# Routing of a two-layer macaron block in four groups of eight tiles, with fixed regions for the experts

## What was changed

A mixture's routing is done in four groups of eight tiles. Each expert owns a fixed region of 4096 rows, and running counts carry from group to group, so a group's slots do not depend on later groups. Each group's 16 scatters wait for that group's slots only. Normalising, turning, logits, choice and placing of group g are interleaved with the shared expert's chunks on all engines. After the last group a table of the 72 tiles' addresses and experts is laid out, and SyncE reads each tile's address into a register before its load. A region buffer takes 29 fills of 585 KB instead of 8; of the two buffers' 58 fills 16 are issued early and 42 beside attention, three in each of 14 units.

```diff
+GROUPS = B
+GT = NT // GROUPS
+REGION = B * T
+FILLS = -(-(E * REGION + P) // (FILL * P))
+class Regions:
+    EARLY = 15
+    def fill(self, sp, j, m):
+        sp.dma_start(self.parts[j][:, ds(m, 1), :].rearrange("p a n -> p (a n)"),
+                     self.k.filler[:, :, :].rearrange("p r f -> p (r f)")).then_inc(self.k.filled, 16)
+    def fill_early(self, sp):
+        for m in range(self.EARLY):
+            self.fill(sp, 0, m)
+        self.fill(sp, 1, FILLS - 1)
+    def fill_beside(self, sp, step):
+        self.fill(sp, 0, step + self.EARLY)
+        for c in range(2):
+            self.fill(sp, 1, step * 2 + c)
...
@@ attention, SyncE, once for each unit
                 put_maxima(i, n, 1)
+                if exists(i, n + 2):
+                    k.regions.fill_beside(sp, u)
                 if exists(i, n + 1):
                     put_maxima(i, n + 1, 0)
...
@@ routed_stage, SyncE
+            sp.wait_ge(r["table_ready"], 1)
             sp.wait_ge(scattered, 16 * CHOICES * NT)
             def load(n, j):
                 if within(n):
+                    row = nc.values_load(
+                        m["address"][0:1, ds(n, 1)], engines=[mybir.EngineType.SP], min_val=0, max_val=E * REGION,
...
-                    sp.dma_start(rows[j][:, :], slots[ds(n * P, P), :]).then_inc(loaded[j], 16)
+                    sp.dma_start(rows[j][:, :], slots[ds(row, P), :]).then_inc(loaded[j], 16)
...
@@ routed_stage, VectorE: the order
+            norm(0)
...
+            shift(0)
+            norm(1)
+            first_choice(0)
+            second_choice(0)
+            hide(0, 0)
+            hide(0, 1)
+            place_rows(0)
+            for g in range(1, GROUPS):
+                n = 2 * g - 1
+                hide(n - 1, 2)
+                part(n - 1)
+                hide(n, 0)
+                if g + 1 < GROUPS:
+                    norm(g + 1)
+                add(n - 1)
+                shift(g)
+                hide(n, 1)
+                first_choice(g)
+                hide(n, 2)
+                second_choice(g)
+                hide(n + 1, 0)
+                add(n)
+                place_rows(g)
+                hide(n + 1, 1)
+                part(n)
+            n = CHUNKS - 1
+            hide(n - 1, 2)
+            part(n - 1)
+            lay_table()
+            hide(n, 0)
+            add(n - 1)
+            hide(n, 1)
+            hide(n, 2)
+            part(n)
+            add(n)
...
@@ routed_stage, TensorE: the order
+            turn_rows(0)
+            logits(0)
+            turn_rows(1)
             pe.wait_ge(s["added"], nth(0))
+            for n in range(CHUNKS):
+                g = (n + 1) // 2
+                up(n, 0)
+                if n:
+                    down(n - 1)
+                if n % 2 and g < GROUPS:
+                    logits(g)
+                elif n and n % 2 == 0:
+                    count(g)
+                    if g + 1 < GROUPS:
+                        turn_rows(g + 1)
+                up(n, 1)
+                up(n, 2)
+                if n == 0:
+                    count(0)
+            down(CHUNKS - 1)
...
@@ routed_stage, ScalarE: the order
+            copy_turned(0)
+            exponents(0)
+            copy_turned(1)
+            copy_rows(0)
+            for h in range(Q):
+                silu_of(0, h)
+            for g in range(1, GROUPS):
+                n = 2 * g - 1
+                upper(n - 1)
+                silu_of(n, 0)
+                exponents(g)
+                silu_of(n, 1)
+                silu_of(n, 2)
+                silu_of(n + 1, 0)
+                if g + 1 < GROUPS:
+                    copy_turned(g + 1)
+                copy_rows(g)
+                silu_of(n + 1, 1)
+                upper(n)
+                silu_of(n + 1, 2)
...
@@ routed_stage, POOL
-            pool.wait_ge(k.filled, k.fills)
-            for c in range(CHOICES):
-                pool.wait_ge(r["rows_ready"], c + 1)
-                if c:
-                    pool.wait_ge(r["copied"], CHUNKS)
-                for n in range(NT):
+            pool.wait_ge(k.filled, FILLED)
+            for g in range(GROUPS):
+                for c in range(CHOICES):
+                    pool.wait_ge(r["slots_ready"], g * CHOICES + c + 1)
+                    if c:
+                        pool.wait_ge(r["copied"], g + 1)
+                    for n in range(g * GT, (g + 1) * GT):
                         pool.indirect_dma_start(...).then_inc(scattered, 16)
```

More of the change, by code:

```diff
@@ L129, in recycle_stage @@
     nc = k.nc
-    numbers = sorted(sem.num for sem in k.used)
+    runs = []
+    for number in sorted(sem.num for sem in k.used):
+        if runs and number == runs[-1][-1] + 1:
+            runs[-1].append(number)
+        else:
+            runs.append([number])
     with nc.Block() as block:
@@ L133, in _ @@
         def _(sp):
-            sp.sem_clear(range(numbers[0], numbers[-1] + 1))
-    assert numbers == list(range(numbers[0], numbers[-1] + 1)), numbers
+            for run in runs:
+                sp.sem_clear(range(run[0], run[-1] + 1))
     for sem in k.used:
@@ L187, in load_beside @@
         sp.dma_start(dst, src).then_inc(weights_in, 16)
[L188 to L191, removed]
+    if buffers:
+        k.regions = Regions(k)
+        k.regions.fill_early(sp)
     sp.wait_ge(weights_in, 16 * len(weights))
@@ L981, in moe_constants, with __init__ @@
     }
-CONSTANTS = {"rank": [P, NT, E], "before": [P, P], "ones": [P, P], "runs": [P, E, NT], "tile_starts": [P, E, NT],
+CONSTANTS = {"rank": [P, NT, E], "before": [P, P], "ones": [P, P], "runs": [P, E, GT + 1], "regions": [P, E, 1], "tile_starts": [P, E, NT],
              "slot_tile": [P, SLOT_TILES, E], "target": [P, CHOICES, NT]}
-FILLED = 16 * SLOT_TILES // FILL
+class Regions:
+    EARLY = 15
+    def __init__(self, k):
+        self.k = k
+        self.rows = [k.nc.dram_tensor(f"regions{j}", (FILLS * FILL * P, ROW), F32).ap() for j in range(2)]
+        self.parts = [rows.rearrange("(p m r) f -> p m (r f)", p=P, r=FILL) for rows in self.rows]
+    def fill(self, sp, j, m):
[5 more added lines that the diff above has]
+        self.fill(sp, 1, FILLS - 1)
+    STEPS = FILLS - EARLY
+    def fill_beside(self, sp, step):
+        self.fill(sp, 0, step + self.EARLY)
+        for c in range(2):
+            self.fill(sp, 1, step * 2 + c)
+FILLED = 16 * 2 * FILLS
+assert 2 * Regions.STEPS == FILLS - 1
 def routed_stage(k, w, m, slots, results, split, scattered):
@@ L1005, in routed_stage @@
     with ExitStack() as ctx:
[L1006 to L1010, removed]
+        t = {n: k.sb(n, [P, GT, E], ctx=ctx) for n in "shifted prob rest hot hot1 hot2 place_in".split()}
+        t.update({n: k.sb(n, [P, GT, 1], ctx=ctx) for n in "one two place inv slot1 slot2".split()})
+        counts, up_to = (k.sb(n, [P, E, GT + 1], ctx=ctx) for n in ("counts", "up_to"))
+        over = k.sb("over", [P, E, NT], ctx=ctx)
+        found, tiles, tiles_to = (k.sb(n, [P, E, 1], ctx=ctx) for n in ("found", "tiles", "tiles_to"))
+        passed_by, passed_tiles = (k.sb(n, [P, SLOT_TILES, E], ctx=ctx) for n in ("passed_by", "passed_tiles"))
+        expert, first, place = (k.sb(n, [P, SLOT_TILES, 1], ctx=ctx) for n in ("expert", "first", "place_of"))
         sh_silu = [k.sb(f"sh_silu{j}", [P, CH], ctx=ctx) for j in range(2)]
@@ L1072, in hide, with add @@
                                   ALU.mult).then_inc(s["hidden_done"], 1)
-            def add(n, c):
+            def add(n):
                 dve.wait_ge(s["down_done"], nth(n + 1))
[L1076 to L1083, removed]
@@ L1093, in _, with part @@
-            link(dve.reciprocal(t["two"][:, :, :], t["one"][:, :, :]))
-            link(dve.tensor_tensor(t["prob"][:, :, :], t["prob"][:, :, :], wide(t["two"][:, :, :]), ALU.mult))
+                tokens = k.x[:, chunk_tiles(n), :]
+                dve.scalar_tensor_tensor(tokens, sh_down_ps[n % 2], 0.5, tokens, ALU.mult, ALU.add).then_inc(s["added"], 1)
+            def part(e):
+                if split:
+                    dve.wait_ge(r["upper_ready"], e + 1)
+                    for name in ("gate", "up"):
+                        last = dve.tensor_tensor(w[name][:, e, :].bitcast(F32R), w[name][:, e, :],
+                                                 k.upper[name][:, e, :].bitcast(F32), ALU.subtract)
+                    last.then_inc(r["parted"], 1)
@@ new lines, in norm, with shift @@
+            def norm(g):
+                for c in range(g * 2, g * 2 + 2):
+                    for j in range(c * TC, (c + 1) * TC):
+                        last = dve.tensor_scalar(m["rows"][0][:, j, 0:D], k.x[:, j, :], k.mean[:, j:j + 1],
+                                                 k.rstd[:, j:j + 1], ALU.subtract, ALU.mult)
+                    last.then_inc(r["xn_ready"], 1)
+            def shift(g):
+                dve.wait_ge(r["logits_ready"], g + 1)
+                link(dve.reduce_max(t["one"][:, :, :], logits_ps, AX.X))
```

(147 more changed lines are left out.)

62 lines of the change are left out of this document (28 added, 34 removed).

## What the kernel has to compute

```python
x = x + 0.5 * _L0_ffn_ref(_layernorm(x), ...)          # token mixing
x = x + _L0_attn_ref(_layernorm(x), ...)               # attention, 16 heads of 8
x = x + 0.5 * _L0_ffn_ref(_layernorm(x), ...)          # token mixing
x = x + 0.5 * _L1_ffn_ref(_layernorm(x), ...)          # mixture 1
x = x + _L1_attn_ref(_layernorm(x), ...)               # linear recurrence
x = x + 0.5 * _L1_ffn_ref(_layernorm(x), ...)          # mixture 2

def _L1_ffn_ref(x, gate_w, expert_gate, expert_up, expert_down, shared_gate, shared_up, shared_down):
    xf = x.reshape(-1, H)                               # 4096 x 128
    shared = _ffn(xf, shared_gate, shared_up, shared_down)
    probs = softmax(xf @ gate_w.T)                      # 8 experts
    topw, topi = top_k(probs, 2)
    topw = topw / (topw.sum(-1, keepdims=True) + 1e-20)
    comb = zeros((T, E)).at[arange(T)[:, None], topi].add(topw)
    # sum over the experts e of _ffn(xf, e) * comb[:, e]; _ffn is silu(x @ gw.T) * (x @ uw.T) @ dw.T, 352 wide
    return shared + routed
```

## Where the time went without the edit

| | before |
|---|---|
| median of 3 runs | 1635.24 us (1632.47 to 1635.45) |
| the profiled execution's own time | 1635.16 us |
| its span | 1633.4 us |
| TensorE busy (matmuls) | 1413.8 us, 87% |
| VectorE busy | 1085.0 us, 66% |
| ScalarE busy | 893.8 us, 55% |
| POOL busy | 342.3 us, 21% |
| mean granted clock of TensorE | 0.917 |
| DMA, mean over the span | 85.33 MB, 52 GB/s |

### One profiled run, no edit

One profiled execution on the slowest core, in us unless ns is written; L12 is line 12 of the kernel. 1 busy time (PEld: TensorE's weight loads), 2 busy tenths in 40 slices (PEclk: granted clock), 3 DMA queues, 4 the chain that ended last, 5 costly groups with the idle time before them and its releaser, 6 DMA issues. The chain is left out here.

```text
span 1633.4 us, 28910 instructions
## 1 busy us (share of the span) xinstructions
PE 1413.8 (87%) x8120; PEld 759.1 (46%) x8121; DVE 1085.0 (66%) x1904; ACT 893.8 (55%) x1989; POOL 342.3 (21%) x343
## 2 busy tenths in 40 slices
PE   4778999999999999999999677949996587769991
PEld 3431333333333333333332465639995374469991
DVE  4879788888888888888883485415553765235552
ACT  5430677777777777777778653315453532135550
POOL 2240000000000000000000012754443205734444
PEclk9885999999999999999999786979998678979996
DMA  7623011111001111110100000122221201122215
GB/s 229 254 77 94 19 38 38 37 36 36 16 21 36 37 37 37 36 30 14 30 19 1 1 1 17 53 58 62 59 61 48 76 1 40 53 62 60 60 52 158
DMA packets 65985, 85.33 MB, mean 52 GB/s; under 512 B 13794, under 2 KB 54120, under 8 KB 63232
## 3 DMA queue, kind: packets, MB, share of 16 engines
q1 hardware_dynamic: 57216, 67.59, 14.2%
q0 software_dynamic: 8704, 16.93, 3.1%
HBM read 51.68 MB, written 33.57 MB: 52 GB/s over the span
## 5 line engine op out<-in xcount | busy, mean ns | idle before, releaser
L816 DVE TENSOR_REDUCE attend_maxima<-attend_s 128x1 f32<-128x1024 f32 x512 | 603.1, 1220 | 100.1 <-PE attend_s L724 99.1
L890 ACT ACTIVATE attend_weights<-attend_st 128x512 f32<-128x512 f32 x992 | 538.4, 594 | 227.7 <-PE attend_st L740 227.7
L740 PE MATMUL attend_st<-mix_q,mix_k 74*128 74x512 bf16 x992 | 309.8, 387 | 0.3 <-ACT attend_weights L890 0.3
L724 PE MATMUL attend_s<-mix_k,mix_q 72*128 72x512 bf16 x1024 | 281.5, 396 | 12.8 <-SPq L63 7.9
L750 PE MATMUL attend_pv<-attend_weights,attend_v 128*32 128x512 f32 x2048 | 274.5, 608 | 0.6 <-ACT attend_weights L890 0.6
L740 PEld LDWEIGHTS attend_st<-mix_q,mix_k 74*128 74x128 bf16 x992 | 77.5, 97 | 311.1 <-ACT attend_weights L890 280.2
L1362 POOL DMA_INDIRECT results<-moe_y,moe_index x144 | 141.5, 983 | 186.4 <-DVE moe_y L1178 180.2
L724 PEld LDWEIGHTS attend_s<-mix_k,mix_q 72*128 72x128 bf16 x1024 | 98.1, 99 | 154.6 <-DVE attend_maxima L816 31.7
L1161 DVE TENSOR_TENSOR moe_hidden<-moe_silu,moe_up 128x352 f32<-128x352 f32 x144 | 75.1, 521 | 124.8 <-ACT moe_silu L1329 117.0
L705 POOL COPY attend_v<-mix_values 128x256 f32 (+1 forms) x16 | 6.4, 400 | 699.7 <-PE attend_pv L750 697.4
L1329 ACT ACTIVATE moe_silu<-moe_gate 128x352 f32<-128x352 f32 x144 | 66.8, 464 | 149.9 <-PE moe_up L1262 149.9
(11 more groups left out here) (219 smaller groups left out, 1931.7 us busy)
## 6 DMA issues: line engine op xcount, KB each, us to landing
mix_q<-query_parts SPq DMA_DIRECT2D x96, 192.0 KB
slots<-filler SPq DMA_DIRECT2D x16, 585.0 KB, 15.9
moe_rows<-slots SPq DMA_DIRECT2D x144, 65.0 KB, 1.8
mix_k<-key_parts SPq DMA_DIRECT2D x96, 48.0 KB
recur_both<-results SPq DMA_DIRECT2D x4, 1024.0 KB, 9.6
output_both<-results SPq DMA_DIRECT2D x4, 1024.0 KB, 9.6
query_parts<-mix_q_parts SPq DMA_DIRECT2D x24, 128.0 KB, 2.3
results<-moe_y,moe_index POOLq DMA_INDIRECT x144
```

Of the source, the lines that this page charges most:

```text
L724: last = pe.matmul(s1_ps[m % 2][:, j * CH:(j + 1) * CH], q1[n % 2][:, half, r, t * P:(t + 1) * P], k1[n % 2][:, j * CH:(j + 1) * CH], star ...
L740: pe.matmul(bank, k2[n % 2][:, kt * P:(kt + 1) * P], q2[n % 2][:, half, r, :], start=True, stop=True).then_inc(s["st_full"], 1)
L816: dve.reduce_max(maxima[n % 2][:, half, m % G, m // G:m // G + 1], s1_ps[m % 2][:, :], AX.X)\
L890: act.activation(weights[kt % 2][:, r, :], score_bank(i, n, m * 4 + r)[0], ACT.Exp, scale=SCALE)\
```

## Timing with the edit

The kernel now needs 1.7% less time.

The changed kernel takes 1606.9 us (median of 4 runs, 1605.32 to 1609.15) against 1635.01 us: a ratio of 0.9832, 95% interval 0.9815 to 0.9849. It is 28 us faster; the spans of the two profiled executions differ by 26.1 us.

The account below looks back on a forecast made before the run. Each mixture was taken as bound by routing, 64 serial POOL scatters, then experts. Scatters starting about 14 us earlier, less POOL idling near 3 us in two gaps, gave some 9 us per mixture, 18 in two: 1617 us, range 1603 to 1633.

Parts of the forecast that it names:

- The scatters bound the stage: Both mixtures: a serial chain of routing, 64 POOL scatters (82.7 us in the first), then experts; shared expert hidden under the scatters.
- The first group's slots: Stage head: a quarter of 21.3 us, about 8 choosing and placing, about 8 for interposed work; some 22 us against 36.6.
- The groups would come every 23.5 us: Later groups: cadence about 23.5 us against 20.7 of scattering; POOL idles near 3 us in two of three gaps.
- the 18 of the forecast: Whole kernel: last scatter ends some 9 us earlier per mixture; two mixtures give about 18 us, so 1617 us.
- Turning (the transposes of the normalised rows) and logits: TensorE, each next group: turning and logits take 5.3 us of the cadence of about 23.5 us.
- VectorE's routing would leave 2 to 3 us per group uncovered: Each next group: the part of its routing that VectorE does not hide adds 2 to 3 us to the cadence.
- the two shared chunks: Shared expert between groups: the next group's slots need two chunks of 512 tokens, 7.83 us each, 15.7 us together.
- Reading the address costs perhaps 1 us: Experts' loads: reading each tile's address into a register costs perhaps 1 us once; experts' order and number stay.
- The fills moved beside attention: Attention: the 42 moved fills, three per unit, meet idle DMA engines.
- The strongest way to the other side: Interleaved VectorE routing and Exp/Silu switching stretch groups to 30 us, scatters span 111 us: about 1663 us; slower chance 0.12.

## Review

### Why the forecast had the direction and the mechanism, and 10 us too little gain

The main cause of the 28 us: in both kernels a mixture's experts start when POOL has issued its 64 scatters, one at a time at about 1.28 us, and the last has landed, after which the rows are loaded back from DRAM. Before, the first scatter waited for the routing of all 32 tiles, 36.6 us into the stage; after, for that of eight tiles, 23.7 us into it. POOL then never waits again, so the whole 13 us reach the end of the stage, 13.1 us in the first mixture and 12.7 in the second. This was shown by moving that start alone: with the first group's scatters held back until the second group's slots were known, and nothing else changed, the first scatter came 15.9 us later, the stage grew by 15.8 us, and the kernel took 1644.1 us. With the fixed regions but routing all tiles at once it took 1633.6 us, no faster than before (ratio 0.9998, interval 0.9988 to 1.0007).

Point by point:

- *The scatters bound the stage, and the shared expert is hidden under them.* So it was. In the first mixture TensorE stood idle for 22.0 us before the experts in the kernel before and 8.5 us in the changed one, each time waiting for rows to come back from DRAM.
- *The first group's slots would take some 22 us instead of 36.6, an earlier start by 14 us.* They took 23.7 us, an earlier start by 12.9 us. The total was good to 2 us, in part because two errors met: the first group's logits arrived 8.5 us into the stage and not 5.3, as its normalising, turning and logits follow one another instead of overlapping with those of other tiles, and the rest took 15.2 us and not 16.
- *The groups would come every 23.5 us, against 20.7 us of scattering, so that POOL would idle near 3 us in two of three gaps and only 9 us of the 14 would remain.* This is the step that failed. (That only two gaps were counted was right: group 2's normalising and turning lie ahead of the first slots, and the first gap is short.) The groups came 17.4, 21.0 and 20.8 us apart, POOL took 20.4 to 20.7 us for each, and the first short gap gave a lead of 4.1 us that was still 3.4 us at the last group. No gap arose. In a kernel whose groups were slowed by idle work on VectorE to 23.4 us, what was forecast did happen: POOL idled 3 us in two gaps, the first mixture's stage was 116.0 us instead of 109.5, and the kernel took 1623.9 us. So the mechanism held, and the size of the cadence was off by 2.6 us. Even in that kernel the gain was 11 us and not the 18 of the forecast, whose other terms were a little too kind. For the first mixture of the changed kernel the account is: 9 us forecast; 1.7 less, as the start came 12.9 us earlier and not 14.6; 0.7 less for reading the address; 5.6 more for two gaps of 2.8 that did not arise; and 0.9 more, as the 64 scatters took 81.8 us and not 82.7. That makes 13.1.
- *Why the cadence was mis-sized.* Turning (the transposes of the normalised rows) and logits were put down at 5.3 us per group, a quarter of the 21.3 us that all 32 tiles took at the head of the stage. That stretch ran at the lower of TensorE's two clocks. The view by windows of the kernel before has the row (start and end, length in us; busy us and number of instructions of PE, which is TensorE, of its weight loads, of VectorE, ScalarE and POOL; the granted clock, here 0.50; the DMA share and GB/s):

```profile
969.70:991.00 21.30, 20.14 (x97) 19.78 (x98) 8.48 (x35) 6.06 (x9) 0.00 (x0) 0.50 0.00 1
```

  In the changed kernel only the first two groups' turning and the first logits fall into such a stretch; the rest stands between dense matmuls of the shared expert. The windows of the first group's turning and logits and of one steady group, and TensorE's timeline for the same work at either clock:

```profile
970.70:978.20 7.50, 5.78 (x24) 4.92 (x24) 1.45 (x8) 2.48 (x3) 0.00 (x0) 0.50 0.00 0
1028.20:1049.20 21.00, 19.58 (x104) 12.61 (x103) 13.74 (x44) 11.03 (x17) 16.12 (x17) 1.00 0.17 55
```

```profile
970.93 1.11 PE L1291 MATMUL moe_turn<-ident,mix_moe_rows 128*128 128x128 f32 x4 [7.47 <-DVE mix_moe_rows L1138]
...
974.60 3.58 PE L1298 MATMUL moe_ht<-w_router,mix_moe_xt 128*128 128x8 f32 x16 [0.69 <-ACT mix_moe_xt L1412]
...
1028.29 0.33 PE L1304 MATMUL moe_ht<-moe_hot,w_before 128*128 128x64 f32 x2
...
1028.69 0.61 PE L1291 MATMUL moe_turn<-ident,mix_moe_rows 128*128 128x128 f32 x4
1030.07 0.63 PE L1291 MATMUL moe_turn<-ident,mix_moe_rows 128*128 128x128 f32 x4 [0.78 <-ACT mix_moe_xt L1412]
1030.54 1.02 PE L1313 MATMUL moe_gate<-mix_moe_xt,w_gate 128*128 128x512 f32 x2
...
1038.42 1.85 PE L1298 MATMUL moe_ht<-w_router,mix_moe_xt 128*128 128x8 f32 x16
1040.13 1.10 PE L1313 MATMUL moe_gate<-mix_moe_xt,w_gate 128*128 128x512 f32 x2
...
1046.40 2.94 PE L1323 MATMUL moe_down<-w_down,moe_sh_hidden 128*128 128x128 f32 x24 [0.64 <-DVE moe_sh_hidden L1119]
1049.18 0.33 PE L1304 MATMUL moe_ht<-moe_hot,w_before 128*128 128x64 f32 x2
```

  Four transposes take 1.11 us at a granted clock of 0.50 (1.2 GHz) and 0.61 us at 1.00 (2.4 GHz), and a group's logits 3.58 and 1.85 us. These two levels are the ones that the Trainium skill's page "TensorE: Matmul & The Clock Gate" (Part 1: The HAM clock gate) gives, and the trace agrees: 0.50 and 1.00 of 2.4 GHz. From the first turning at 1028.69 to the next matmul at 1030.54 it is 1.85 us, and the logits take 1.71 us to the next matmul at 1040.13: 3.6 us per group, not 5.3.
- *VectorE's routing would leave 2 to 3 us per group uncovered.* In the steady group TensorE stood still for 0.64 us waiting for VectorE's product, ahead of a down projection (the line at 1046.40). VectorE's chain on eight tiles, 0.22 us per operation instead of 0.42, fits between the shared expert's pieces. So the clock is not the whole of the 2.6 us: turning and logits took 1.7 us less than forecast, and this wait 1.9 us less (0.64 against a middle of 2.5). Two terms went the other way, 0.4 us for the matmuls that count tokens per expert (1028.29 to 1028.69), which the forecast left out, and 0.6 us for the two shared chunks (16.3 us and not 15.7). From 23.5 us that leads to the 20.9 us between 1028.29 and 1049.18.
- *Reading the address costs perhaps 1 us.* From the end of the last scatter to the first load it was 1.34 us before and 2.07 us after, 0.7 us more. The forecast named this cost and left it out of its sum: its 18 us are twice the 9 us by which the last scatter was to end earlier.
- *The fills moved beside attention meet idle DMA engines.* No cost shows. The first mixture starts at 969.68 us before and 969.75 after, and at 965.6 to 969.4 in the traces of four other kernels with the same fills, so a cost, if there is one, is smaller than these traces tell apart. Between 330 and 640 us, inside attention, the DMA engines' busy share was 0.12 before and 0.20 after.
- *The strongest way to the other side, a group stretched to 30 us by VectorE's order and by ScalarE switching between Exp and Silu.* It did not come. The switches are there, six table loads for groups 2 to 4 in each mixture, but half of them are done while ScalarE waits anyway. ScalarE's timeline of the second group:

```profile
993.23 1.28 ACT L1422 ACT_TABLE_LOAD   x1
999.05 0.26 ACT L1422 ACTIVATE moe_prob<-moe_shifted 128x64 f32<-128x64 f32 x1 [4.54 <-DVE moe_shifted L1145]
999.33 1.28 ACT L1429 ACT_TABLE_LOAD   x1
1000.62 0.60 ACT L1429 ACTIVATE moe_sh_silu<-moe_gate 128x512 f32<-128x512 f32 x1
```

  The load of the Exp table runs ahead of the wait for the logits; the one back to Silu costs 1.31 us from the Exp's end to the next Silu. The Trainium skill's page "ScalarE: Activation LUTs" (What ACT_TABLE_LOAD costs) puts a load at about 1283 ns and a switch at about 2.66 us with a drain. The load agrees, 1.28 us; the drain does not show in this trace.

### What to carry to other kernels

Where a serial queue of transfers (here 64 scatters of 1.28 us on one engine) ends a stage, what counts is when it starts and whether it ever runs dry; work beside it costs nothing as long as it ends before the queue does. In the changed kernel TensorE's shared work ends 8.5 us before the first rows are back (10.6 in the second mixture), so by an estimate from these two waits some 8 to 10 us of each mixture could still come off the scatters before that work sets the end. When a producer is cut into groups, compare the groups' cadence with the consumer's time per group, and count the lead that a short first gap gives: a cadence some 0.4 us slower than the consumer (20.9 against 20.5 us) cost nothing here, as the lead lasted. Price moved TensorE work by rows at the clock of the place that it moves to: a row from the stretch at half clock put 5.3 us where 3.6 were taken.

### What the runs showed of the hardware

At the head of the mixture, in the kernel before, TensorE worked through the transposes and the logits of all 32 tiles for 21.3 us and was granted 0.50 of its clock over the whole stretch; in the steady groups of the changed kernel the same work, between the shared expert's matmuls, ran at 1.00. What sets the level no run here separates. The 64 scatters of a mixture went out at 0.96 us each (median) and 0.30 us from one to the next, and this held when VectorE was busy for 67 us of the stage instead of 52. And 42 fills of 585 KB, with which the traffic rose from 85.33 to 110.43 MB, ran beside attention with no later end of it in any trace: the first mixture began between 965.6 and 969.75 us with them, and at 969.68 without.
